# Sharing the eight stores of a scan row between two issuing queues

## The edit

The eight stores of a row keep their blocks and their number, and get an index from 0 to 7. SyncE issues those from 0 to 4 and ScalarE those from 5 to 7. ScalarE issues them at the end of a row's work, behind the normalizing of stream 1, and waits there for the flips of the row before, as SyncE does. All eight still count on the same semaphore, so `flip_out` waits for the same 128 counts.

```diff
+    SP_BLOCKS = 5
+    BLOCKS = 8
...
+        def flipped_block(h, buf, block):
+
+            q, half, jh = block // 4, block // 2 % 2, block % 2
+            at = q * C + half * BL
+            dst = out_blocks[W:B, bass.ds(h, 1), jh, :, q, half * BL:(half + 1) * BL]
+            src = staged[at:at + BL, buf, :].rearrange("p (m jh c) -> p m jh c", jh=2, c=BL)
+            return dst.rearrange("m h j c -> (h j) m c"), src[:, :, jh, :]
...
-                for q in range(2):
-                    for half in range(2):
-                        at = q * C + half * BL
-                        for jh in range(2):
-                            dst = out_blocks[W:B, bass.ds(h, 1), jh, :, q, half * BL:(half + 1) * BL]
-                            src = staged[at:at + BL, buf, :].rearrange("p (m jh c) -> p m jh c", jh=2, c=BL)
-                            sp.dma_start(dst.rearrange("m h j c -> (h j) m c"),
-                                         src[:, :, jh, :]).then_inc(flip_stored[buf], 16)
+                for block in range(SP_BLOCKS):
+                    dst, src = flipped_block(h, buf, block)
+                    sp.dma_start(dst, src).then_inc(flip_stored[buf], 16)
...
+            def store_flipped(h, buf):
+
+                rows_flipped = held(act, h + 1)
+                alone(act, setup_done)
+                for s in range(NS):
+                    act.wait_ge(out_flipped[s], rows_flipped)
+                for block in range(SP_BLOCKS, BLOCKS):
+                    dst, src = flipped_block(h, buf, block)
+                    act.dma_start(dst, src).then_inc(flip_stored[buf], 16)
...
+                    if wave == 1 and not begins:
+                        store_flipped(it * STEPS + i - 1, (i + 1) % 2)
...
+            store_flipped(H - 1, 1)
```

## The computation

```python
# x: (16, 64, 128, 64) f32 = batch, rows h, positions n, channels c
x = x + mix(group_norm(x))               # per-head 128x128 mixing of the positions
x = x + scan(group_norm(x), W)           # W: (9, 64, 64)

def scan(x, W):                          # along the 64 rows, one after the other
    carry = x[:, 0]
    outs = [carry]
    for h in range(1, 64):
        carry = x[:, h] + relu(conv1d_same(carry, W))   # 9 taps over 128 positions
        outs.append(carry)
    return stack(outs, axis=1)
```

## Where the time went without the edit

| what | value |
|---|---|
| median of 3 runs | 889.72 us |
| the profiled execution | 889.27 us, its span 887.5 us |
| busy PE / DVE / ACT / POOL | 796.1 / 618.7 / 612.5 / 448.3 us |
| TensorE clock granted, mean | 0.991 of full speed |
| chain that ended last | PE 42%, SPq 23%, issue 15%, DVE 7% |
| SPq on L296, the flipped stores | 22% of the span |
| POOL on L390, waiting for DVE's flip on L756 | 162.2 us |
| DVE on L756, waiting for the DMA out<-staged | 103.8 us |

### One profiled run, no edit

The page is one execution under the profiler, slowest core; times in us unless marked ns, Lnnn a source line. Parts: engine busy times, 40 slices in busy tenths (PEclk is TensorE's granted clock), DMA queues, the critical chain, the costliest instruction groups (busy, mean ns, idle before and its releaser), DMA issues.

```text
span 887.5 us, 20606 instructions
## 1 busy us (share of the span) xinstructions
PE 796.1 (90%) x5478; PEld 710.1 (80%) x5478; DVE 618.7 (70%) x1664; ACT 612.5 (69%) x1398; POOL 448.3 (51%) x416
## 2 busy tenths in 40 slices
PE   1878888888799999999999999998989999999993
PEld 1555555555699999999999999998978988988983
DVE  7677777777578888887887878675545555555552
ACT  2477777777768888887888888877645555555551
POOL 1666565556365666655656565653434334433432
PEclk9999999999999999999999999999999999999997
DMA  9334343433143444433444442221333333333333
GB/s 187 63 77 90 80 88 78 87 80 86 29 102 86 96 96 97 94 88 73 95 95 95 96 95 50 49 48 33 62 59 62 62 62 62 63 61 62 64 62 61
DMA packets 307608, 68.20 MB, mean 77 GB/s; under 512 B 274772, under 2 KB 307540, under 8 KB 307540
## 3 DMA queue, kind: packets, MB, share of 16 engines
q1 hardware_dynamic: 307540, 67.45, 37.9%
HBM read 33.85 MB, written 33.55 MB: 76 GB/s over the span
## 4 chain that ended last, share of the span: by engine, by line
PE 42%; SPq 23%; issue 15%; DVE 7%; ACT 6%; POOL 3%; DMA 1%; ACTq 1%; DVEq 0%; POOLq 0%
SPq L296 22%; PE ps_conv L941 13%; PE ps_mix L855 8%; PE ps_conv L945 6%; PE ps_mix L857 6%; PE ps_in L870 5%; ACT x_paired L451 4%; PE ps_out L933 2%; PE ps_small L844 2%; POOL xs L363 2%; DVE x_sb L668 1%; POOL total L390 1%; DVE st L579 1%; DVE st L675 1%; DVE carry L769 1%
## 5 line engine op out<-in xcount | busy, mean ns | idle before, releaser
L390 POOL TENSOR_TENSOR total<-x_paired,carry 128x256 f32<-128x256 f32 x256 | 206.3, 806 | 293.9 <-DVE staged L756 162.2
L363 POOL TENSOR_TENSOR xs<-x_sb,rstd 128x512 f32<-128x512 f32 x128 | 232.7, 1845 | 94.0 <-DVE rstd L650 66.9
L451 ACT ACTIVATE x_paired<-ps_in,shift 64x256 f32 (+1 forms) x512 | 238.4, 466 | 7.8 <-POOL total L390 1.1
L510 ACT ACTIVATE carry_h<-carry 128x256 fp32r<-128x256 f32 x252 | 105.9, 420 | 177.1 <-DVE carry L769 172.9
L941 PE MATMUL ps_conv<-carry_h,wh 128*128 128x256 f32 x1280 | 219.4, 302 | 4.9 <-ACT carry_h L510 4.9
L490 ACT ACTIVATE rows<-x_paired,shift,rstd 128x128 f32 (+1 forms) x512 | 221.1, 480 | 1.4 <-DVE shift L698 1.2
L945 PE MATMUL ps_conv<-carry_l,wh 128*128 128x256 f32 x1280 | 202.8, 289 | 10.1 <-DVE carry_l L779 8.4
L941 PE MATMUL ps_conv<-carry_h,wl 128*128 128x256 f32 x1280 | 197.4, 285 | 0.0
L945 PEld LDWEIGHTS ps_conv<-carry_l,wh 128*128 128x128 f32 x1280 | 171.9, 189 | 21.7 <-DVE carry_l L779 21.4
L941 PEld LDWEIGHTS ps_conv<-carry_h,wh 128*128 128x128 f32 x1280 | 175.9, 191 | 14.5 <-ACT carry_h L510 5.8
L941 PEld LDWEIGHTS ps_conv<-carry_h,wl 128*128 128x128 f32 x1280 | 173.4, 190 | 0.0
(11 more groups left out here) (74 smaller groups left out, 366.6 us busy)
## 6 DMA issues: line engine op xcount, KB each, us to landing
x_sb<-in_x_dram SPq DMA_DIRECT2D x64, 512.0 KB, 4.1
out_dram<-staged SPq DMA_DIRECT2D x128, 128.0 KB, 2.4
out_dram<-staged SPq DMA_DIRECT2D x512, 32.0 KB, 1.5
x_paired<-in_L_conv_W_dram SPq DMA_DIRECT2D x2, 80.0 KB, 2.8
x_paired<-in_L_conv_W_dram SPq DMA_DIRECT2D x2, 64.0 KB, 2.6
x_paired<-v_attention_centers_dram SPq DMA_DIRECT2D x1, 0.0 KB
x_paired<-v_attention_spreads_dram SPq DMA_DIRECT2D x1, 0.0 KB
bias_col<-v_token_proj_n_bias_dram SPq DMA_DIRECT2D x1, 0.5 KB, 5.5
```

What stands on the lines that cost most here:

```text
L363: nc.gpsimd.tensor_tensor(xs[:, c % 2, heads, :, :], src, rstd1[:, m:G:2].unsqueeze(1).unsqueeze(1).to_broadcast([P, CG, CR, V]), ALU.mult ...
L390: nc.gpsimd.tensor_tensor(total[s][:, :].rearrange("p (w j) -> p w j", w=WS), x1_rows(wave, it, i, 1, s * WS, WS)[:, 0, :, :], carry[s][:, ...
L451: ins = nc.scalar.activation(dst[q * C:(q + 1) * C, r:HR:2, :], src[:, q, :, :], ACT.Identity, bias=shift1[r * C:(r + 1) * C, e:e + 1])
```

## Timing with the edit

New time over old: 0.9553, so faster.

The kernel after takes 850.30 us (median of 4 runs, 849.04 to 851.85), the one before 890.56 us in the same comparison (4 runs, 887.7 to 891.79). The ratio is 0.9553, 95% interval 0.9523 to 0.9584: 40 us or 4.5% less.

The account below looks back on a forecast made before the run. The prediction took SyncE's issuing of eight stores a row to bound the second scan. Moving three to ScalarE was to shorten 62 rows by 0.29 us each, 18 us, giving 872 us, with a range of 857 to 888 us.

Parts of the forecast that it names:

- eight issues on SyncE set the pace: Second scan: SyncE's eight store issues, about 0.51 us each, and one row's waits make VectorE's flip come every 4.14 us.
- the row would be about 3.85 us: Second scan, three issues moved to ScalarE: a row of about 3.85 us, winning 62 x 0.29, 18 us.
- 4.03 us (ScalarE's work and its issues end to end): ScalarE, second scan: 2.38 us of work plus 1.65 of issues a row without overlap; gain about 8 us.
- 3.6 to 3.7 (the first issues overlapping the last normalizing): ScalarE, second scan: first issues run during the last normalizing (0.48 us), so rows take 3.6 to 3.7 us; gain about 30 us.
- at most 0.50 us on some 62 rows could be won, 31 us: Second scan: ceiling of the gain, from the 4.14 us row down to TensorE's 3.64 us pace.
- the end would gain 1.5 us, three issues: End of the second scan: the last row has three issues fewer behind it on SyncE, 1.5 us.
- the 18 us of the rows: Second scan: 62 rows, each 0.29 us shorter, give the 872 us forecast.
- `carry_h` may come later without harm, TensorE having slack: Second scan: `carry_h` comes later than before, but TensorE has some 0.7 us of slack there.
- the 0.7 us of the prediction: Second scan: TensorE's slack for a later `carry_h`, put at some 0.7 us.
- The rival named, a slower kernel bound by ScalarE: Issues costing ScalarE 0.65 us or more: row 4.4 us, kernel about 904 us; slower by over 0.5% had chance 0.08.

## Afterwards

### Why the prediction was wrong

The prediction was 872 us, with a range of 857 to 888; the kernel took 850.3. The main cause of the outcome is the one it named: before, SyncE's queue needed about 0.50 us to issue a store and issued eight for each row of the second scan, which set a pace of 4.26 us a row where TensorE's chain needs 3.63. With five it no longer binds, and ScalarE issues the other three at nearly no cost. With SyncE issuing seven and ScalarE one, the kernel took 858.9 us; with all eight on SyncE and half the bytes in each, 888.5 us beside 889.2. The size came out too small, in three places.

- **That eight issues on SyncE set the pace**: right. The chain of waits had SyncE's queue with 22% of the span before, and after has none of that line among its first. The gain is that of issue time alone, since landing stayed at 1.5 to 1.7 us. With all eight stores on SyncE and half the bytes in each, the row stayed at 4.26 us. The Trainium skill, DMA: Bandwidth & Descriptors, "Issuing engines are not separate DMA queues", says that issuing from several engines only saves the sequencer's time to start a transfer, usually small beside the transfer. This trace agrees with the first part; the second turns round here: one issue, 0.50 us, is small beside its 1.5 us to landing, but landings overlap and issues on one queue do not, and eight of them were longer than the rest of the row.
- **That the row would be about 3.85 us, halfway between 4.03 (ScalarE's work and its issues end to end) and 3.6 to 3.7 (the first issues overlapping the last normalizing)**: this is the step that failed most. The row took 3.65 us. These 0.20 us on 62 rows are 12 of the 22 us by which the forecast was too high. The trace shows the first store issued ahead of the start of the second normalizing, by 0.28 us in the written-out last rows (832.18 against 832.46) and by 0.03 us in a row of the loop (723.37 against 723.40). The part of the issues that outlasts the normalizing delays `carry_h` in the loop by some 0.4 us, and TensorE's weight loads wait for it 0.3 us in all from 650 to 830 us. The other end was measured too: with a wait that keeps the issues behind the normalizing, the kernel took 879.6 us and the row 4.15 us. Leaving ScalarE's three stores out brought 2.3 us. So the likeliest case was not halfway but at the lower end, for two reasons that the prediction itself named: the queue runs ahead of the engine, and TensorE has slack for the rest of the delay.
- **That at most 0.50 us on some 62 rows could be won, 31 us**: too small. The 4.14 us of before came from one pair of neighbouring flips. The mean of rows 10 to 60 was 4.26 us, as SyncE also loses time elsewhere: the chain of before shows 1.02 us from issue to issue at every turn of the eight-row loop, against 0.65 between other rows, and single issues of 1.53 us (at 640 us) and 1.64 us (at 658 us, the only one of the two within rows 10 to 60). By an estimate from these numbers they make some 0.07 of the 0.12 us between 4.14 and 4.26. The scan from first to last row became 34.0 us shorter in the profiles.
- **That the end would gain 1.5 us, three issues**: 5.5 us in the profiles. The forecast of 872 us counted only the 18 us of the rows and left even these 1.5 us out; with them it would have been 870. The last issue counted, but so did a backlog: before, the last flips waited 3.23 us for stores that SyncE had still to get to, and when they could start, at 878.88, it had 14 issues left to make alone; after, the longest wait there was 0.34 us, and the 14 issues left from 843.9 us on were shared, nine on SyncE and five on ScalarE.
- **That `carry_h` may come later without harm, TensorE having slack**: right for three issues. In the loop `carry_h` starts 0.44 us after `carry` is done instead of 0.04, and TensorE loses next to nothing. With the issues kept behind the normalizing the distance is 1.08 us, and there TensorE's weight loads wait 20.9 us for `carry_h` from 650 to 830 us. So the slack lies between the two, which fits the 0.7 us of the prediction. The rival named, a slower kernel bound by ScalarE, did not occur with three; it did with five on ScalarE, 894.7 us and 4.41 us a row, and there `carry_h` waited for the queue.

The range rested on the 31 and 1.5 us as a ceiling; the first had been taken from a single row, and the second left out the backlog. The low end, 857 us, was in truth near what a fully hidden issue gives with those undersized terms, and the middle was hedged towards an end-to-end sum that the kernel does not have.

What stays open: why SyncE's loop takes 1.02 us from issue to issue at its turn, why single issues take over 1.5 us, and why single rows of the loop on ScalarE reach 4.3 us and more. No run bears on these three.

### What to carry to other kernels

Count the issues of a queue for each turn of the loop and multiply by their spacing, registers included: a queue that computes nothing can set the pace while TensorE reads 97% busy, and then one issue moved (eight to seven) brought three quarters of the gain. Put the moved issues behind engine instructions that are already handed over. What outlasts these delays the engine's next instruction, even where the profile names another releaser, and it is free only as long as the engine that is fed has slack for it: three on ScalarE were nearly free, five made the kernel slower than before. And take the pace of a loop from fifty rows and not from two, with the backlog at its end as a term of its own.

### What was unexpected of the hardware

- ScalarE's queue issued a store before the normalizing that stands ahead of it in the program had started on the engine: 0.28 us before in the last rows (832.18 against 832.46), 0.03 us before in a row of the loop. Keeping it behind cost 29 us in all.
- The time of an issue did not follow the bytes: 0.316 us on SyncE's queue with 32 KB and with 16 KB, and 0.34 us on ScalarE's with 32 KB. It is not the same for every transfer, though. In the kernel before, from 300 to 500 us, a store of 128 KB held the queue for 0.61 us and a load of 512 KB for 0.39 us (the lines give ns, min/median/max); why the smaller one takes longer is not shown.

```profile
L281 SPq DMA_DIRECT2D out_dram<-staged x69: 595/608/846, 303.4 to 499.9; - x69
```

```profile
L246 SPq DMA_DIRECT2D x_sb<-in_x_dram x17: 382/391/561, 304.8 to 490.1; - x17
```
